# Attention sublayers: projection bias in the weights, sums and inverses in one transfer each, later reciprocals and scalings

## The diff under test

The bias of the projection is put into one spare row of its weights (the row that meets a head's sum times its inverse, which is 1), and GpSimd's addition of the bias to the residual goes. The four stores of sums of a pair become one, with a stride over partitions, and the four spreads of inverses become one that fills all 128 partitions. In VectorE's order the inversion and the scalings of a pair stand one step later; in a later chunk the scalings of the last pair but one and the inversion of the last stand further down among the fills. The first keyed scores of a chunk no longer wait for all side banks, the second ones do.

```diff
@@ -425,10 +424,8 @@
 
                 P_ = c * PAIRS + p
                 pool.wait_ge(s_o, DUOS * (P_ + 1))
-                for k in range(4):
-                    row = k * OUT_SLOT + HD
-                    pool.dma_start(chip.row_sums[P_, k:k + 1], oT[row:row + 1, p]).then_inc(s_sum_out, 16)
-                pool.wait_ge(s_sum_out, 64 * (P_ + 1))
+                pool.dma_start(chip.row_sums[P_], oT[HD:P:OUT_SLOT, p]).then_inc(s_sum_out, 16)
+                pool.wait_ge(s_sum_out, 16 * (P_ + 1))
                 if P_:
                     pool.wait_ge(s_inv_out, 16 * P_)
                 pool.dma_start(sums[:], chip.row_sums[P_].rearrange("e x -> (e x)").rearrange("(a b) -> a b", a=T)).then_inc(s_sum_in, 16)
@@ -437,30 +434,18 @@
                 pool.wait_ge(s_inv_out, 16 * (P_ + 1))
                 if P_:
                     pool.wait_ge(s_scaled_o, DUOS * P_)
-                for k in range(4):
-                    row = k * OUT_SLOT
-                    pool.dma_start(inv[row:row + HD], chip.inverses[P_, k:k + 1].broadcast_to([HD, CT // 2])).then_inc(s_wide, 16)
-
-            def out_bias(c):
-                pool.wait_ge(s_xn, DUOS * (c + 1))
-                at = chip.res[:, c * CTILES:(c + 1) * CTILES, :]
-                pool.tensor_tensor(at, at, chip.ob[:].unsqueeze(1).broadcast_to([T, CTILES, C]), ALU.add).then_inc(s_bias, 1)
+                pool.dma_start(inv[:], chip.inverses[P_].unsqueeze(1).broadcast_to([4, OUT_SLOT, CT // 2])).then_inc(s_wide, 16)
 
             for b in range(BUFS):
                 pool.tensor_copy(ka[:, b].rearrange("p (i k) -> p i k", i=CHUNK),
                                  chip.onehot[:].unsqueeze(1).broadcast_to([P, CHUNK, HW])).then_inc(s_onehot, 1)
             pool.memset(v[:, :, :, HD:], 1.0).then_inc(s_ones, 1)
-            pool.memset(inv[:], 0.0).then_inc(s_zero, 1)
             pool.wait_ge(s_onehot, BUFS)
-            pool.wait_ge(s_zero, 1)
-            out_bias(0)
             for c in range(NCH):
                 for p in range(PAIRS):
                     scatter(c, p)
                     if p >= BUFS:
                         spread_sums(c, p - BUFS)
-                if c == 0:
-                    out_bias(1)
                 for p in range(BUFS, PAIRS - (c == NCH - 1)):
                     spread_sums(c, p)
 
@@ -549,7 +534,7 @@
                 dve.tensor_tensor(oT[:, PAIRS - 1, at], oT[:, PAIRS - 1, at], bias[:, 0, at], ALU.mult).then_inc(s_scaled_o, 1)
 
             def scale(c, p, g):
-                dve.wait_ge(s_wide, 64 * (c * PAIRS + p + 1))
+                dve.wait_ge(s_wide, 16 * (c * PAIRS + p + 1))
                 at = slice(g * HW, (g + 1) * HW)
                 dve.tensor_tensor(oT[:, p, at], oT[:, p, at], inv[:, at], ALU.mult).then_inc(s_scaled_o, 1)
 
@@ -567,7 +552,9 @@
                 for n in range(NF):
                     if by[n] == "dve":
                         empty(dve, "dve", c, n)
-                        if c and n == 11:
+                        if c and 5 <= n < 5 + 2 * DUOS:
+                            scale(c - 1, PAIRS - 2, (n - 5) // 2)
+                        if c and n == 5 + 2 * DUOS:
                             invert(c - 1, PAIRS - 1)
                         if c and n >= slots_01 and (n - slots_01) // 2 < DUOS:
                             scale(c - 1, PAIRS - 1, (n - slots_01) // 2)
@@ -576,7 +563,6 @@
                     if s < CHUNK:
                         values(c, s)
                 if c:
-                    dve.wait_ge(s_bias, c)
                     for jj in range(CHUNK):
                         k = side(c, "o", jj)
                         dve.wait_ge(s_side, k + 1)
@@ -588,24 +574,23 @@
                         row_max(c, s + AHEAD)
                     if c + 1 < NCH and s < CTILES:
                         norm(c + 1, s)
-                    p, i = divmod(s - CHUNK - 5, CHUNK)
+                    p, i = divmod(s - CHUNK - 6, CHUNK)
                     if p >= 0 and i == 0:
                         invert(c, p)
-                    p, i = divmod(s - 2 * CHUNK - 2, CHUNK)
+                    p, i = divmod(s - 2 * CHUNK - 3, CHUNK)
                     if p >= 0 and i < DUOS:
                         scale(c, p, i)
                 if c == NCH - 1:
                     invert_last(0)
                     invert_last(1)
-                for g in range(DUOS):
-                    scale(c, PAIRS - 2, g)
+                    for g in range(DUOS):
+                        scale(c, PAIRS - 2, g)
             c = NCH - 1
             scale_last(0)
             scale_last(1)
             for g in range(2, DUOS):
                 invert_last(g)
                 scale_last(g)
-            dve.wait_ge(s_bias, NCH)
             for jj in range(CHUNK):
                 t = c * CTILES + 2 * jj
                 dve.wait_ge(s_last, jj + 1)
@@ -671,8 +656,11 @@
                 if i % GROUP == 0:
                     pe.wait_ge(s_row, 32 * (u // GROUP + 1))
                 if s == 0:
+                    pe.wait_ge(s_neg, c * NG + 2)
+                    if c:
+                        pe.wait_ge(s_side_out, side(c, "o", CHUNK - 2))
+                if s == 1:
                     pe.wait_ge(s_side_out, side_count[0] if c == 0 else 3 * CHUNK)
-                    pe.wait_ge(s_neg, c * NG + 2)
                 if u >= 2:
                     pe.wait_ge(s_exp, u - 1)
                 for kt in range(2):
@@ -1604,9 +1592,10 @@
         a[k + "wqk"], a[k + "wv"] = halves(w[:, 0:2 * C]), halves(w[:, 2 * C:])
         wo = np.zeros((2, 2, OUT_SLOT, PAIRS, C), np.float32)
         wo[:, :, 0:HD] = o.reshape(PAIRS, 2, HD, C).transpose(1, 2, 0, 3)
+        wo[:, 0, HD, 0] = f(n + "proj_b")
         a[k + "wo"] = wo.reshape(P, PAIRS, C)
         a[k + "qkb"] = np.ascontiguousarray(b[0:2 * C].reshape(QKT, P).T)
-        a[k + "vb"], a[k + "ob"] = rows(b[2 * C:], T), rows(f(n + "proj_b"), T)
+        a[k + "vb"] = rows(b[2 * C:], T)
 
         at = np.arange(GRID)[:, None] - np.arange(GRID)[None, :] + GRID - 1
         for heads, name in ((8, "rel8"), (4, "rel4")):
```

More of the change, by code:

```diff
@@ L96, in __init__ @@
         self.vb = sb("vb", [T, C])
-        self.ob = sb("ob", [T, C])
         self.rel8 = sb("rel8", [P, 2, GRID, P])
@@ L134, in mixer_loads @@
     d = chip.d
-    held = {"wqk": chip.wqk, "wv": chip.wv, "wo": chip.wo, "qkb": chip.qkb, "vb": chip.vb, "ob": chip.ob,
+    held = {"wqk": chip.wqk, "wv": chip.wv, "wo": chip.wo, "qkb": chip.qkb, "vb": chip.vb,
             "rel8": chip.rel8, "rel4": chip.rel4}
@@ L301, in side @@
         return c * CHUNK + jj if kind == "v" else 2 * CHUNK + jj
-    s_xn, s_bias, s_fill, s_emptied = sem("normed"), sem("out_bias"), sem("bank_filled"), {e: sem(f"emptied_by_{e}") for e in ("act", "dve")}
+    s_xn, s_fill, s_emptied = sem("normed"), sem("bank_filled"), {e: sem(f"emptied_by_{e}") for e in ("act", "dve")}
     s_side, s_side_out = sem("side_filled"), sem("side_emptied")
@@ L310, in attention @@
         "sums_stored", "sums_in", "sums_inverted", "inverses_stored", "inverses_in", "heads_scaled"))
-    s_onehot, s_ones, s_zero, s_weights = sem("onehots_set"), sem("ones_set"), sem("inverses_zeroed"), sem("keys_scaled")
+    s_onehot, s_ones, s_weights = sem("onehots_set"), sem("ones_set"), sem("keys_scaled")
     s_last, s_tail, s_stats = sem("projected"), sem("residual_added"), sem("stats_taken")
```

## The computation

```python
x = x + attention(layernorm(x))          # layers 0, 2, 3
# attention, per image and head:
attn = einsum('bqd,bkd->bqk', q * scale, k)
attn = attn + rel_h[:, :, :, :, None] + rel_w[:, :, :, None, :]
attn = softmax(attn, axis=-1)
out = einsum('bqk,bkd->bqd', attn, v)
return out @ proj_w.T + proj_b
```

## Baseline

| | us |
|---|---|
| median of three runs | 2522.42 |
| profiled execution, its own time | 2541.47 |
| span of the profile | 2539.4 |
| TensorE busy | 2145.0 (84%) |
| VectorE busy | 1063.3 (42%) |
| ScalarE busy | 826.4 (33%) |
| GpSimd busy | 740.5 (29%) |
| mean granted TensorE clock | 0.888 |

### Its profile

One profiled execution on the slowest core, in us unless ns is written; L12 is line 12 of the kernel. 1 busy time (PEld: TensorE's weight loads), 2 busy tenths in 40 slices (PEclk: granted clock), 3 DMA queues, 4 the chain that ended last, 5 costly groups with the idle time before them and its releaser, 6 DMA issues. The chain is left out here.

```text
span 2539.4 us, 49909 instructions
## 1 busy us (share of the span) xinstructions
PE 2145.0 (84%) x18104; PEld 1841.0 (72%) x18105; DVE 1063.3 (42%) x2476; ACT 826.4 (33%) x1472; POOL 740.5 (29%) x1011
## 2 busy tenths in 40 slices
PE   3999997897495997999996899990998997799992
PEld 2776866897374996776865899990676876699992
DVE  3552555221553344563556322224463555522222
ACT  0242241453210442242241254443143152133334
POOL 3253131343000002153141344331344142234441
PEclk9987996899795898998996699995898997599996
DMA  3322126111102200232126211112221224211114
GB/s 105 53 43 43 26 40 201 31 38 31 51 0 68 76 17 2 40 53 45 24 43 201 79 40 39 39 36 81 39 51 20 46 47 124 90 38 40 38 39 124
DMA packets 66438, 142.17 MB, mean 56 GB/s; under 512 B 23299, under 2 KB 49597, under 8 KB 65016
## 3 DMA queue, kind: packets, MB, share of 16 engines
q0 software_dynamic: 36448, 74.79, 13.7%
q1 hardware_dynamic: 29848, 65.40, 8.6%
HBM read 83.73 MB, written 25.07 MB: 43 GB/s over the span
## 5 line engine op out<-in xcount | busy, mean ns | idle before, releaser
L1239 PE MATMUL pH_f<-xT_f,own_f 96*128 96x128 f32 (+3 forms) x4224 | 512.5, 278 | 2.0 <-DVE xT_f L1308 2.0
L1239 PEld LDWEIGHTS pH_f<-xT_f,own_f 96*128 96x128 f32 (+1 forms) x4224 | 497.2, 194 | 3.6 <-DVE xT_f L1308 3.6
L1248 PE MATMUL pY_f<-w,hT_f 128*128 (+1 forms) x2112 | 374.7, 327 | 3.0 <-DVE y_f L1319 3.0
L525 DVE TENSOR_REDUCE nm_a<-banks_a 98x2 f32<-98x392 f32 x576 | 298.9, 561 | 165.8 <-PE banks_a L657 165.4
L1248 PEld LDWEIGHTS pY_f<-w,hT_f 128*128 128x128 f32 (+1 forms) x2112 | 339.1, 186 | 4.5 <-issue 4.2
L473 ACT ACTIVATE pr_a<-banks_a 98x784 f32<-98x784 f32 x288 | 235.3, 819 | 281.8 <-PE banks_a L697 171.4
L1286 ACT ACTIVATE hT_f<-pH_f 128x384 f32<-128x384 f32 (+1 forms) x352 | 168.1, 477 | 472.3 <-PE pH_f L1239 472.3
L657 PE MATMUL banks_a<-ka_a,qa_a 48*98 48x196 f32 x2304 | 255.4, 340 | 16.3 <-DVE nm_a L525 15.9
L1214 POOL DMA_INDIRECT expert_rows_out<-y_f,dst x144 | 142.5, 990 | 430.7 <-DVE y_f L1319 421.2
L681 PE MATMUL banks_a<-qa_a,ka_a 49*98 49x196 f32 x2304 | 236.5, 343 | 6.7 <-issue 3.4
L657 PEld LDWEIGHTS banks_a<-ka_a,qa_a 48*98 48x98 f32 x2304 | 179.0, 162 | 70.9 <-DVE nm_a L525 55.8
(11 more groups left out here) (201 smaller groups left out, 2640.4 us busy)
## 6 DMA issues: line engine op xcount, KB each, us to landing
w<-in_L_w_dram SPq DMA_DIRECT2D x6, 4608.0 KB
qa_a<-bias_a POOLq DMA_DIRECT2D x144, 98.0 KB, 4.2
rows_c<-expert_rows_out SPq DMA_DIRECT2D x40, 294.0 KB
qa_a<-qk_a POOLq DMA_DIRECT2D x72, 98.0 KB, 3.8
ka_a<-qk_a POOLq DMA_DIRECT2D x72, 98.0 KB, 4.5
expert_rows_in<-xn POOLq DMA_DIRECT2D x12, 588.0 KB, 29.7
inv_a<-inverses POOLq DMA_DIRECT2D x132, 49.0 KB, 2.2
rel<-in_L_rel_dram SPq DMA_DIRECT2D x3, 1792.0 KB
```

The source lines that it names most:

```text
L525: dve.tensor_reduce(nm[:, g % 2, hh, j], banks[0:T, score_bank(u, hh), 0:DUO].rearrange("p (t k) -> p t k", t=2), AX.X, ALU.max, negate=Tr ...
L1239: ins = pe.matmul(pH[:, k % 2, g, j * rows:(j + 1) * rows], own[0:kk, k % 2, kt, f:f + P], xT[0:kk, k % 2, kt], start=kt == 0, stop=kt == 1)
L1248: ins = pe.matmul(pY[:, 0:C], hT[:, k % 2, j], w2[:, bass.ds(e * (KF * C) + j * C, C)], start=j == 0, stop=j == KF - 1)
```

## Timing with the edit

Run time went up by 2.6%.

The changed kernel takes 2592.56 us (median of four runs, 2577.84 to 2612.21) against 2523.49 us before: ratio 1.0255, 95% interval 1.0191 to 1.0319, so it is slower. I had forecast 2511 us. The profiled execution has a span of 2601.4 us, 62.0 more than the one before (whose own time, 2541.47 us, is above all four runs of that kernel).

The account below looks back on a forecast made before the run. TensorE was taken to pace the three attention sublayers, with VectorE and GpSimd mattering only where they hold it up. 2522.4 - 7 - 3 - 1 = 2511 us, between 2503 and 2520.

Parts of the forecast that it names:

- The step on the sublayer's end: At each attention sublayer's end, one store and one broadcast cover TensorE's gap before the projection; 7 us won of 8.2.
- The slower end: Wide broadcast and lone store land so late that each sublayer's projection starts 3 us later: about 2531 us; chance 0.05.
- The step on the later places: Within a chunk, standing one step later removes the rest of VectorE's waits for sums at the inversions; 3 us.
- The keyed scores: TensorE's 1.14 us wait before them goes, but the next scores need the row maximum; 0.3 us per sublayer, 1 in all.
- The bias addition: On GpSimd, two of 6.7 us per sublayer run beside other work and hold up nobody; counted as zero.

## Review

### Why the prediction was wrong

**Main cause.** The changed kernel was to be 0.5% faster and is 2.55% slower, because the one transfer that spreads the inverses over 128 rows is carried by four of the 16 DMA engines. It lands 7.5 us after issue in the median, up to 11.6; the four transfers before took 2.2 each, and all four were there 3.7 us after the issue of the first. With the four transfers put back, at the same doubled bytes and with all else of the change kept, the ratio to the kernel before went from 1.0255 to 1.0026; with the one transfer put into the kernel before, alone, it was 1.0403. The Trainium skill, on the page "DMA: Bandwidth & Descriptors", section "Why a DMA increments its semaphore by 16 and not by 1", says that the number of engines is the largest up to 16 that divides the slowest dimension (of more than one element) of both sides. On the side of the source that dimension was 16 copies of one row before and is 4 heads now; the trace agrees, with a flat DMA share of 0.24 while the engines stand still and wait for this transfer.

**The step on the sublayer's end failed.** I counted the issue that falls away (2.9 us per sublayer, 7 us in all) and took the wider transfer's landing as little worse, because I priced it by its bytes. Issue did fall, from 1.92 and 1.96 us to 0.59 and 0.73. But from the first issue of the spread to the scaling it took 7.09 us instead of 3.60, and TensorE's gap ahead of the projection grew from 2.80 to 6.05 us; over three sublayers the gaps grew by 10.7 us where I had counted 7 as won. With the one store of sums kept and four spreads of 32 rows the three gaps total 3.5 us instead of 8.2: 4.7 us could be had there.

**The slower end was seen, its place and price were not.** I named a late landing that delays the projection by 3 us, and it came (3.25 in the first sublayer). I priced it at the sublayer's end alone, at 2531 us. In the middle of a chunk (8 images, 48 steps of scores, maxima and exponents), VectorE stands in its order at the first scaling (4.38 us in the first chunk), takes no row maxima, and TensorE stops for 3.40 us. Then its granted clock goes from 1.00 to 0.50 and stays there some 20 us while TensorE is busy. In the stretches of the six chunks where such stops lie 74.4 us were lost. Of the 62.0 us that the span grew, 43.3 are TensorE busy longer at the same number of matmuls. I had looked only at VectorE's waits for sums, the long ones at a chunk's end, and not at its waits for inverses between the steps, where the next scores need the maxima that VectorE doesn't take while it stands.

**The step on the later places failed too.** I gave 3 us for reciprocals that stand a step later. The wait at the reciprocals did shrink, from 52.9 to 12.8 us, but GpSimd waits for the reciprocal before it may send the next pair into the slots from which TensorE takes queries and keys. With the spread as four transfers and the later places, TensorE waited 7.4 us for the slots and the ratio to the kernel before was 1.0026; with four transfers and the reciprocals and scalings of the step loop back in their old places the wait was 0.2 us and the ratio 0.9933. So the later places cost about 0.9% there, and gained nothing; that the slots are the whole of it is not shown. The one spread put alone into the kernel before cost 4.03% and the whole change 2.55%; which of the other parts take that much back stays open, as no run put the later places beside the slow spread alone.

**The keyed scores: near the forecast.** I had given 0.3 us per sublayer for scores that start earlier. Their wait of 1.14 us went, and the next scores still waited for the row maximum behind the residual additions. The maxima are stored once in four steps. From the first to the third such store of a second chunk, the stretch that holds the projection of the first, it took 31.58, 31.59 and 31.59 us before in the three sublayers and 31.36, 31.35 and 31.35 after: some 0.2 us each. With the spread alone changed it was 31.58 to 31.60.

**The bias addition was not free.** I counted GpSimd's addition of the bias to the residual, which the change took out, as zero because it ran beside other work. The timeline of the kernel before shows what I had not looked at:

```profile
166.21 6.72 POOL L447 TENSOR_TENSOR res<-res,ob 98x3072 f32<-98x3072 f32 x1
169.80 3.37 DVE L554 TENSOR_TENSOR oT_a<-oT_a,inv_a 128x196 f32<-128x196 f32 x1
...
173.69 1.06 PEld L657 LDWEIGHTS banks_a<-ka_a,qa_a 48*98 48x98 f32 x8 [2.16 <-DVE nm_a L525]
173.70 1.63 PE L657 MATMUL banks_a<-ka_a,qa_a 48*98 48x196 f32 x8 [1.76 <-DVE nm_a L525]
```

VectorE's scaling took 3.37 us instead of 0.35 and ended as GpSimd's addition ended (172.93); TensorE stood 1.76 us and the granted clock was 0.52 from 173 to 185 and 0.50 from there to 200. From the store of maxima at 170.18 to the second one of the next chunk at 266.12 it took 95.9 us before, and 81.2 after (182.78 to 263.93). In the profiled executions this gain of 14.8 us hides part of the loss. In the other two sublayers the same scaling took 3.27 and 3.31 us and TensorE stood 1.67 and 1.71 us, but the clock did not fall at once, and the stretch became only 1.4 and 1.9 us shorter. With four spreads, and with the reciprocals and scalings of the step loop in their old places, it took 81.16, 80.85 and 81.14 us, so the moved scalings of the step loop are not what made it shorter. No run took the addition out alone. Its price on the medians is not shown, as the profiled execution of the kernel before (2541.47 us) is above all its four runs (at most 2532.1).

### What to carry to other kernels

When transfers are joined into one, look at the outermost dimension of both sides and at the DMA share while it runs, not at issue time and bytes: here 392 KB on four engines were ready for VectorE 7.09 us after the issue, and as four times 98 KB 4.01 us after the first issue. Where several transfers count on one semaphore, look at what waits for the last of them, not at the landing of each. An engine that works in order turns one late buffer into a stop of everybody who waits for its other work; here a stop of TensorE of 3.40 us was followed by some 20 us at half the clock, and the stretch around it lost 14.3 us. Before an operation is called free since it runs beside others, compare the longest with the median duration of what runs beside it.

### What the runs showed of the hardware that was not expected

- The number of DMA engines that a transfer gets: share 0.24 for one transfer from four rows, 0.24 for two transfers from two rows each, 0.83 at the peak for four transfers from one row each, the same bytes.
- A scaling of VectorE with both operands in SBUF waited for GpSimd's addition to end: 3.37, 3.27 and 3.31 us against a median of 0.35, once in each sublayer. The Trainium skill, on the page "SBUF — State Buffer", section "SBUF: two separate sides", calls the port pair of these two an exclusive lock that is held for a whole instruction. The trace agrees, as the scaling ended 0.22 to 0.24 us after the addition each time.
- The clock after a stop: 3.40 us without TensorE, then 0.50 for some 20 us in which the profile shows TensorE busy nearly all the time. The Trainium skill, on the page "TensorE: Matmul & The Clock Gate", section "What's actually happening", knows two levels, half and full. The windows agree, with 0.50 and 1.00, and values between only where a window holds both.
